# The first block moved into TensorE's loop with ten tables, two of its pairs of one-hot vectors made on ScalarE

**Trace summary.** One profiled execution on the slowest core, in us unless ns is written; L12 is line 12 of the kernel. 1 busy time (PEld: TensorE's weight loads), 2 busy tenths in 40 slices (PEclk: granted clock), 3 DMA queues, 4 the chain that ended last, 5 costly groups with the idle time before them and its releaser, 6 DMA issues.

```text
span 375.8 us, 14200 instructions
## 1 busy us (share of the span) xinstructions
PE 339.8 (90%) x6331; PEld 321.3 (85%) x6331; DVE 262.1 (70%) x501; ACT 104.0 (28%) x212; POOL 251.7 (67%) x267
## 2 busy tenths in 40 slices
PE   6557666999699999999999999999999999999996
PEld 6547565999588998899998998899889998899985
DVE  4999577698262995669784995679684995673121
ACT  3234322123130323222240233122241233122331
POOL 5788777777777777777777777777777677750000
PEclk9899989999698999999999999999999999999999
DMA  6956834243322243214423343314513343310000
GB/s 210 312 193 183 268 108 102 71 101 98 88 66 78 78 108 91 88 49 112 104 65 86 83 108 88 89 51 111 113 55 86 77 107 84 92 42 0 7 0 1
DMA packets 20130, 36.19 MB, mean 96 GB/s; under 512 B 6125, under 2 KB 9069, under 8 KB 20108
## 3 DMA queue, kind: packets, MB, share of 16 engines
q1 hardware_dynamic: 11788, 18.85, 18.1%
q0 software_dynamic: 8320, 17.06, 17.2%
HBM read 35.88 MB, written 0.01 MB: 96 GB/s over the span
## 4 chain that ended last, share of the span: by engine, by line
PE 82%; DVE 9%; issue 4%; ACT 3%; DMA 1%; SPq 0%; DVEq 0%
PE lk L330 18%; PE lk L332 18%; PE gm L365 14%; PE mx L389 12%; PE mx L399 8%; PE tp L343 7%; DVE onehot L567 5%; PE mx L385 3%; DVE table_lo L553 2%; ACT eT L486 2%; DMA idb<-in_id_columns_dram 1%; ACT featsT L493 1%; PE mx L376 1%; DVE gram_i L572 1%; ACT eT L475 0%
## 5 line engine op out<-in xcount | busy, mean ns | idle before, releaser
L308 POOL DMA_INDIRECT rows<-in_tbl_dram,ids_sb x260 | 250.9, 965 | 82.6 <-issue 75.9
L567 DVE TENSOR_SCALAR onehot<-idb,row_of 128x513 fp32r<-128x513 int32 x312 | 205.9, 739 | 22.3 <-PE lk L332 18.3
L330 PE MATMUL lk<-onehot,table_hi 128*128 128x256 f32 x624 | 155.9, 290 | 12.8 <-DVE table_lo L553 12.8
L332 PE MATMUL lk<-onehot,table_lo 128*128 128x256 f32 x624 | 151.5, 283 | 0.0
L330 PEld LDWEIGHTS lk<-onehot,table_hi 128*128 128x128 f32 x624 | 119.6, 192 | 13.9 <-issue 13.6
L332 PEld LDWEIGHTS lk<-onehot,table_lo 128*128 128x128 f32 x624 | 119.3, 191 | 0.2
L572 DVE STREAM_TRANSPOSE gram_i<-gm 128x864 f32<-128x864 f32 x16 | 17.3, 1083 | 73.5 <-PE gm L365 73.5
L475 ACT ACTIVATE eT<-lk 128x512 f32<-128x512 f32 x39 | 26.1, 670 | 153.4 <-PE lk L332 153.4
L365 PE MATMUL gm<-eT 128*27 128x27 f32 x4096 | 53.0, 194 | 15.5 <-issue 7.7
L365 PEld LDWEIGHTS gm<-eT 128*27 128x27 f32 x4096 | 43.9, 104 | 24.8 <-issue 21.9
L389 PE MATMUL mx<-featsT,weights 117*128 117x128 f32 x384 | 54.9, 280 | 1.0 <-ACT featsT L493 0.2
(11 more groups left out here) (26 smaller groups left out, 88.1 us busy)
## 6 DMA issues: line engine op xcount, KB each, us to landing
idb<-in_id_columns_dram SPq DMA_DIRECT2D x39, 258.0 KB
weights<-in_tbl_dram SPq DMA_DIRECT2D x10, 512.0 KB, 5.6
rows<-in_tbl_dram,ids_sb POOLq DMA_INDIRECT x260, 5.7
dT<-in_r_dense_features_dram SPq DMA_DIRECT2D x16, 64.0 KB
weights<-in_W_top_dram SPq DMA_DIRECT2D x1, 702.0 KB
weights<-in_W_top_dram SPq DMA_DIRECT2D x1, 512.0 KB, 3.8
h1T<-in_W_top_dram SPq DMA_DIRECT2D x1, 256.0 KB, 8.6
weights<-in_W_top_dram SPq DMA_DIRECT2D x1, 256.0 KB, 2.6
```

The costliest lines, as they stand in the source:

```text
L308: pool.indirect_dma_start(rows[t % T][:, x - NM0, :], None, tables[f], bass.IndirectOffsetOnAxis(ids_sb[:, t, f:f + 1], 0)).then_inc(rows_ ...
L330: pe.matmul(lk[q % 2][:, h, :], table_hi[:, j, c, :], onehot[q % 3][:, c, BS * h:BS * h + BS], start=(c == 0), stop=False)
L332: last_mm = pe.matmul(lk[q % 2][:, h, :], table_lo[:, j, c, :], onehot[q % 3][:, c, BS * h:BS * h + BS], start=False, stop=(c == VC - 1))
L567: dve.tensor_scalar(onehot[q % 3][:, c, 0:IDP * IDW], idb[n % 2][:, :, 0:IDW], row_of[:, c:c + 1], None, ALU.is_equal).then_inc(onehot_ok, 1)
```

**Old kernel.**

| | before |
|---|---|
| median of 3 runs | 376.3 us (375.81 to 377.29) |
| the profiled execution | 377.93 us, span 375.8 us |
| TensorE matmul busy | 339.8 us, 90% of the span |
| VectorE busy | 262.1 us, 70% |
| ScalarE busy | 104.0 us, 28% |
| GpSimd busy | 251.7 us, 67% |
| mean granted TensorE clock | 0.973 |

**Reference program.**

```python
e = stack([tbl_f[ids[:, f]] for f in range(26)], axis=1)      # 2048 x 26 x 128
sd = einsum('bfd,bd->bf', e, dense)                           # 26 products with the dense row
ss = einsum('bfd,bgd->bfg', e, e)
z = concatenate([dense, sd, ss[:, iu, ju], dense], axis=1)    # iu < ju: 325 pairs
h = maximum(z @ W_top1 + b_top1, 0)                           # 607 -> 512
h = maximum(h @ W_top2 + b_top2, 0)                           # 512 -> 256
y = h @ W_top3                                                # 256 -> 1
```

**Modification.** TensorE's first block becomes the first pass of the loop, with ten tables. Parts that have no tile before them stand under a branch (`pe.If(s > 0)`). The 39 transposes ahead are gone, and so are the gathers of two tables in the first two tiles. Pairs 2 and 4 of the first block get their one-hot vectors from ScalarE: the square of (row - id), then relu(1 - square). VectorE makes the pairs 0, 1 and 3. A semaphore counts the one-hot vectors of each buffer. SyncE's loads are put in another order.

```diff
-    NM0 = 8
-    WARM = 39
-    QUADS = [... for x in range(NM, F, QUAD)] + [list(range(NM0, NM))]
+    QUADS = [list(range(x, min(x + QUAD, F))) for x in range(NM, F, QUAD)]
+    BY_ACT = (2, 4)
...
 # SyncE
             load_ids(0, 1)
+            load_ids_for_act(0)
             load_table(2)
...
-            for j in range(RAW, NM0 + 1):
+            for j in range(RAW, NM):
                 load_table(j)
                 if j == 3:
-                    load_ids(0, 2)
-                if j == 5:
                     load_ids(0, 3)
+                if j == 4:
+                    load_ids_for_act(1)
                 if j == 7:
                     load_ids(1, 2)
...
 # TensorE
-            for _ in range(WARM):
-                pe.transpose(tp[0][:, 0, :], ident[:, :], ident[:, :])
-            first_block()
-            with pe.Fori(1, S) as s:
-                later_block(s)
-            end()
+            def any_block(s):
+                for q in range(PAIRS):
+                    look_up_pair(s, q)
+                    if q == 0:
+                        with pe.If(s > 0):
+                            turn_feats(T * s - 1, 1)
+                    else:
+                        turn(s, 0, q - 1)
+                with pe.If(s > 0):
+                    layer1(T * s - 1, 1)
+                gram(s, 0)
+                turn(s, 1, 0)
+                turn(s, 1, 1)
+                with pe.If(s > 0):
+                    layer2(T * s - 1)
+                turn(s, 1, 2)
+                turn_feats(T * s, 0)
+                turn(s, 1, 3)
+                pe.wait_ge(w1s_ok, 1)
+                pe.wait_ge(w1_in, 16)
+                layer1(T * s, 0)
+                gram(s, 1)
+                pe.wait_ge(w2_in, 16)
+                layer2(T * s)
+            with pe.Fori(0, S) as s:
+                any_block(s)
...
 # ScalarE
+            def compare_squares(j, chunks):
+                q = BY_ACT[j]
+                act.wait_ge(ida_in, 16 * (j + 1))
+                if q >= HOT:
+                    act.wait_ge(looked_up, q - HOT + 1)
+                for c in chunks:
...
+                    act.activation(square, ida[:, :, 0:IDW], ACT.Square, bias=row_of[:, c:c + 1],
+                                   scale=-1.0).then_inc(square_ok, 1)
+                    act.wait_ge(square_ok, n + 1)
+                    act.activation(onehot[q % HOT][:, c, 0:IDP * IDW], square, ACT.Relu, bias=1.0,
+                                   scale=-1.0).then_inc(onehot_ok[q % HOT], 1)
...
             table_high(1)
+            compare_squares(0, range(0, 4))
             table_high(2)
+            compare_squares(0, range(4, 6))
+            table_high(3)
+            compare_squares(0, range(6, 8))
+            looked_out(0, 0)
+            table_high(4)
+            table_high(5)
+            looked_out(0, 1)
+            items_out(0, 0)
+            compare_squares(1, range(0, 3))
+            table_high(6)
+            table_high(7)
+            looked_out(0, 2)
+            items_out(0, 1)
+            compare_squares(1, range(3, 8))
+            table_high(8)
+            looked_out(0, 3)
+            items_out(0, 2)
+            table_high(9)
+            looked_out(0, 4)
...
 # VectorE
-            for q in range(PAIRS0):
-                compare_ids(0, q)
-                table_low(2 * q)
-                table_low(2 * q + 1)
-            table_low(8)
-            compare_ids(1, 2)
-            features(0)
-            table_low(9)
+            compare_ids(0, 0)
+            # table_low(0), table_low(1)
+            compare_ids(0, 1)
+            # table_low(2) to table_low(5)
+            compare_ids(0, 3)
+            # table_low(6) to table_low(9), and the sum of W1's two dense parts
+            compare_ids(1, 2)
+            features(0)
```

More of the change, by code:

```diff
@@ L71, in dlrm_tower_kernel @@
     NM = len(LOOKED)
-    NM0 = 8
-    PAIRS, PAIRS0 = NM // 2, NM0 // 2
+    PAIRS = NM // 2
     RAW = 3
-    WARM = 39
-    RAW_AT = (0, 1, 2, 0, 1, 2, 0, 1, 2, 2)
+    HOT = 3
+    RAW_AT = (0, 1, 2, 0, 1, 2, 0, 1, 2, 0)
     RAW_COUNT = [RAW_AT[:j + 1].count(RAW_AT[j]) for j in range(NM)]
     order = slot_order(F)
-    assert PAIRS == 5 and PAIRS0 == 4 and ITEMS == 27
+    assert PAIRS == 5 and ITEMS == 27
     Z = F * (F + 1) // 2
@@ L88, in dlrm_tower_kernel, with made_with @@
     assert M1 == 4 and M2 == 2
[L92 to L109, removed]
+    QUADS = [list(range(x, min(x + QUAD, F))) for x in range(NM, F, QUAD)]
+    FILLS = len(QUADS)
+    assert FILLS == 4 and all(len(quad) == QUAD for quad in QUADS)
     MADE = (2, 0, 1, 3, 4)
-    for s in range(1, S):
-        pair_order += [(s, q) for q in MADE]
+    BY_ACT = (2, 4)
+    pair_order = [(0, q) for q in range(PAIRS) if q not in BY_ACT] + [(s, q) for s in range(1, S) for q in MADE]
     pair_at = {what: i for i, what in enumerate(pair_order)}
-    assert all(pair_at[s, q] == pairs_before(s) + MADE.index(q) for s in range(1, S) for q in range(PAIRS))
+    def made_with(s, q):
+        return len(range(q % HOT, PAIRS, HOT)) * s + q // HOT + 1
     MX = ("feats", "h1a", "h1b", "h2")
@@ L134, in dlrm_tower_kernel @@
         idb = [sb(f"idb{j}", [P, IDP, IDW + 1], int32) for j in range(2)]
-        rows = [sb(f"rows{j}", [P, F - NM0, D]) for j in range(T)]
+        ida = sb("ida", [P, IDP, IDW + 1], int32)
+        rows = [sb(f"rows{j}", [P, F - NM, D]) for j in range(T)]
         eT = sb("eT", [P, BS, PITCH])
@@ L140, in dlrm_tower_kernel @@
         row_of = sb("row_of", [P, VC])
-        onehot = [sb(f"onehot{j}", [P, VC, IDP * (IDW + 1)], fp32r) for j in range(3)]
+        onehot = [sb(f"onehot{j}", [P, VC, IDP * (IDW + 1)], fp32r) for j in range(HOT)]
         gram_i = sb("gram_i", [P, ITEMS, SLOT])
@@ L162, in dlrm_tower_kernel @@
         dense_in = [sem(f"dense_in{j}") for j in range(T)]
+        ida_in = sem("ida_in")
+        square_ok = sem("square_ok")
         raw_in = [sem(f"raw_in{j}") for j in range(RAW)]
@@ L170, in dlrm_tower_kernel @@
         y_out = sem("y_out")
-        rows_in = [[sem(f"rows_in{j}_{k}") for k in range(FILLS + 1)] for j in range(T)]
+        rows_in = [[sem(f"rows_in{j}_{k}") for k in range(FILLS)] for j in range(T)]
         pool_steps = sem("pool_steps")
@@ L176, in dlrm_tower_kernel @@
         row_of_ok = sem("row_of_ok")
-        gm_zero = sem("gm_zero")
         w1s_ok = sem("w1s_ok")
@@ L180, in dlrm_tower_kernel @@
         lo_ok = sem("lo_ok")
-        onehot_ok = sem("onehot_ok")
+        onehot_ok = [sem(f"onehot_ok{j}") for j in range(HOT)]
         looked_up = sem("looked_up")
@@ L200, in dlrm_tower_kernel @@
         w2 = weights[:, W2:W2 + M1 * N2].rearrange("p (k n) -> p k n", k=M1)
+        square = gram_i[:, :, :].rearrange("p g f -> p (g f)")[:, 0:IDP * IDW]
         w1d = h1T[:, :, :].rearrange("p m b -> p (m b)")
@@ L222, in load_ids @@
                 if n >= 2:
-                    sp.wait_ge(onehot_ok, VC * (n - 1))
+                    before, r = pair_order[n - 2]
+                    sp.wait_ge(onehot_ok[r % HOT], VC * made_with(before, r))
                 sp.dma_start(idb[n % 2][:, :, :].rearrange("p r w -> p (r w)"),
@@ L227, in load_ids, with load_ids_for_act @@
                              ).then_inc(idb_in[n % 2], 16)
+            def load_ids_for_act(j):
+                if j > 0:
+                    sp.wait_ge(onehot_ok[BY_ACT[j - 1] % HOT], VC * made_with(0, BY_ACT[j - 1]))
+                sp.dma_start(ida[:, :, :].rearrange("p r w -> p (r w)"), id_columns[0, BY_ACT[j], :].partition_broadcast(P)).then_inc(ida_in, 16)
             def load_dense(t):
@@ L264, in _ @@
             sp.dma_start(w1s, W_top1[0:D, :]).then_inc(w1s_in, 16)
+            raw_slot_free(sp, 8)
+            sp.dma_start(w2, W_top2.rearrange("(k p) n -> p k n", p=P)).then_inc(w2_in, 16)
+            raw_slot_free(sp, 9)
             sp.dma_start(w1, W_top1[D:D + Z, :].rearrange("(k p) n -> p k n", p=ZK)).then_inc(w1_in, 16)
-            load_table(9)
             load_ids(1, 0)
             load_ids(1, 1)
-            raw_slot_free(sp, 9)
-            sp.dma_start(w2, W_top2.rearrange("(k p) n -> p k n", p=P)).then_inc(w2_in, 16)
             load_ids(1, 3)
@@ L300, in _ @@
                     pool.sem_inc(pool_steps, 1)
-                for k in fills_of(t):
+                for k in range(FILLS):
                     if t >= T:
-                        pool.wait_ge(turned, fills_before(t - T, k) + 1)
+                        pool.wait_ge(turned, FILLS * (t - T) + k + 1)
                         pool.sem_inc(pool_steps, 1)
@@ L308, in _ @@
                         pool.indirect_dma_start(
-                            rows[t % T][:, x - NM0, :], None, tables[f],
+                            rows[t % T][:, x - NM, :], None, tables[f],
                             bass.IndirectOffsetOnAxis(ids_sb[:, t, f:f + 1], 0)
@@ L314, in _ @@
         def _(pe):
[L316 to L341, removed]
+            def look_up_pair(s, q):
+                if q != 1:
```

(123 more changed lines are left out.)

**Forecast.** TensorE was taken as the limit from the second block on, waiting for VectorE in the first. The sum was 376.3 + 8 (first block) - 4 (stalls) - 3 (clock) + 1 (branches) = 378.3 us, range 372 to 385.

**Outcome.** New time over old: 1.0212, so slower.

The changed kernel took 382.25 us (median of 4 runs, 381.66 to 383.53) against 376.06 us for the kernel before, a ratio of 1.0212, 95% interval 1.0155 to 1.0269. Its profiled execution took 382.29 us, with a span of 380.5 us.

What follows compares the result with a forecast made beforehand.

Steps and rivals of the forecast that it cites:

- The forecast of the first block, 8 us later: TensorE's first block: first Gram near 55 us instead of 43.3, block ends at 76 us instead of 68.0, plus 8 us.
- The last high table was put at 48 us: ScalarE in the first block: ten high tables, two pairs and copies, about 38 us from near 7 us, with some waiting.
- From the last high table to the end of TensorE's fifth pair: End of the first block's pairs: last high table at about 48 us, pair five ends on TensorE near 53 us.
- The stretch from there to the end of the block: First Gram to last layer-2 product: about 21 us instead of 24.7, W1 sum ready earlier, two instruction stalls may shrink.
- The forecast that the loop's first pass gives back 4 us of stalls and 3 us of clock: Second block, formerly the loop's first pass: about 4 us of stalls move into the first block; 3 us of clock return.
- The forecast that branches cost 1 us: Three branches in each loop pass: 0 to 0.2 us each, so 1 us or more over the kernel.
- The way to the other side, 373 us if ScalarE kept up: First block ends by 72 us and branches hide behind queued products: 376.3 + 4 - 7 = 373 us; faster 0.3.

**Why the prediction was right in its direction, and what it mis-sized.**

The forecast was 378.3 us in a range of 372 to 385, a little slower than before; 382.25 us were measured.

**The main cause.** The kernel became slower because two pairs of one-hot vectors were made on ScalarE. With all five pairs made on VectorE, and the loads of their ids moved to suit, it took 374.35 us, level with the kernel before (ratio 0.9975, interval 0.9933 to 1.0016), against 382.25 and 381.80 us for the change (1.0212 and 1.0134); its first block ended at 74.4 us and not at 81.5. By phases, the first block ended 13.45 us later than before, and of that about 7 us are these two pairs and about 7 us the rest of the change, the ten tables above all: with all pairs on VectorE and the first block as straight code too, the first block ended at 75.1 us against 68.0. VectorE then has one pair (5.33 us) and two low tables (2.3 us) more to do ahead of the first Gram. The dropped transposes and the new order of the loads are in that second part, and were not timed apart from it. Eight microseconds came back in the second block and 0.8 us behind it, so that the spans of the two traces differ by 4.7 us; by the medians the slowdown is 6.2 us.

**Why ScalarE was the wrong engine.** VectorE makes a chunk of a one-hot vector in one pass, 5.33 us for the eight of a pair (the forecast multiplied the mean of one and had 5.9). ScalarE needs two passes that wait for each other, and its queue runs in order, so the high tables stand behind them. The groups of the changed kernel, 0 to 82 us (busy us, mean ns of one | idle before):

```profile
L549 DVE TENSOR_TENSOR table_lo<-weights,table_hi 128x1024 fp32r<-128x1024 f32 x10 | 12.1, 1225 | 18.9 <-ACT table_hi L429 18.9
L444 ACT ACTIVATE gram_i<-ida,row_of 128x513 f32<-128x513 int32 x16 | 11.6, 722 | 3.8 <-DMA ida<-in_id_columns_dram 3.5
...
L447 ACT ACTIVATE onehot<-gram_i 128x513 fp32r<-128x513 f32 x16 | 10.1, 634 | 0.5
```

The 16 chunks took 1.43 us each from square to square, 11.4 us a pair, more than twice VectorE's 5.33. VectorE was freed of 10.7 us, and waited 18.9 us for high tables. Its last low table started at 51.35 us; in the kernel with all pairs on VectorE it started at 44.47 us.

The Trainium skill, "ScalarE: Activation LUTs", section "What ACT_TABLE_LOAD costs", gives 186 ns plus 0.833 ns an element for an ACTIVATE with immediate scale and bias, and 93 ns more with a per-partition operand: for 513 elements an estimate of 0.61 us for the relu and 0.71 us for the square. By that rule, the trace agrees within 4% (0.634 and 0.722).

**The forecast of the first block, 8 us later: too small by 5.** The engine and the chain were right; two terms were short. The last high table was put at 48 us and ended at 51.33. ScalarE's work ahead of it was not more than forecast, but its waits were: the forecast left about 3 us for them, and ScalarE sat idle 3.5 us until the ids of its first pair landed at 13.0 us, and 4.8 us for the table that landed at 32.2 us; a chunk also took 1.43 us where the forecast had 1.35. From the last high table to the end of TensorE's fifth pair the forecast had 5 us, and it took 8.1: the low table took 1.2 us and the pair 6.7 (52.73 to 59.4 us), most of it with the clock at its 1.2 GHz level. The granted clock was 0.50 from 52.7 to 58.6 us, after TensorE had waited for that pair, and 0.99 from there to 59.4 us; a product took 0.21 us before and 0.12 us behind that point. With all pairs on VectorE the last pair took 6.6 us (45.84 to 52.43), so the slow pair is not ScalarE's doing. So the first Gram came at 60.9 us and not at 55. The stretch from there to the end of the block, forecast as 21 us instead of 24.7, was 20.6, but not for the reason given that its instruction waits would shrink: the two longest were 2.06 and 1.16 us before, and 2.08 and 1.04 us after. What shortened it was not isolated.

**The forecast that the loop's first pass gives back 4 us of stalls and 3 us of clock: right, a little more.** The second block fell from 50.15 to 42.17 us. When the changed kernel's first block was made straight code again, and nothing else, its second block was 49.9 us long again, with waits called issue of 1.8 and 2.0 us. In time this is worth less than the 8 us of the traces: the ratio to the kernel before rose to 1.0292 from 1.0212 and 1.0134, and with all pairs on VectorE from 0.9975 to 1.0112, which is 3 to 6 us. Six packets of the instruction queue, 0.10 MB, stood in the second block in each of the three traces where the loop began there, and none in the three where it began with the first block and this was read. Behind those waits the granted clock had fallen. In the kernel before it was 1.00 from 90 to 96 us, with TensorE at work up to the wait of 2.50 us at 96.57 us; it was 0.56 from 99 to 105 us, near the 1.2 GHz level, and 1.00 again from 105 to 112 us. With the straight first block it was 1.00 from 100 to 110 us and 0.83 from 110 to 120 us, where its first wait stands; in the changed kernel it is 1.00 from 90 to 120 us. That the clock fell because of the waits is what the order of the rows suggests; it was not isolated.

The Trainium skill, "Runtime: NRT & Kernel Launch", section "Instruction fetch mechanics", says that code comes in 16 KiB blocks of 256 instructions by the sequencer's own DMA queue. By that rule, the trace agrees: a pass of the loop has about 790 matmuls and as many weight loads, 1,580 instructions, an estimate of 99 KiB, and six packets moved 0.10 MB. The same section of the Trainium skill also says that a taken branch to code outside a window of two blocks forces a fetch of the target, and it gives TensorE's instruction memory as 128 KiB, which a loop of 99 KiB would fit into. By the rule of two blocks, this case's trace differs: the loop's later passes, 99 KiB long by that estimate, brought no more packets of that queue and no wait called issue of more than 0.12 us on the chain.

**The forecast that branches cost 1 us: not seen.** No row stood behind that term. From the third block's to the seventh block's last layer 2 a block took 41.8 us before and 41.65 us after, with three branches in each pass. The remainder behind the second block was 0.8 us shorter, not longer.

**The sum.** Forecast were +8 - 4 - 3 + 1 = +2 us, and the traces have +13.45 - 7.98 - 0.8 = +4.7 us. The first block was 5.5 us worse than forecast, and the two other terms together 2.8 us better, so that the forecast of 378.3 us is as near as it is in part by luck: two errors of opposite sign.

**The way to the other side, 373 us if ScalarE kept up:** it did not. That the same kernel with all pairs on VectorE took about that time, 374.35 us, does not bear it out, since there the first block ended at 74.4 us and not by 72.

**What stays open.** Whether the 39 transposes that the change dropped were worth up to 3 us: with them back the kernel took 379.19 us, but its ratio to the kernel before, 1.0181 (1.0092 to 1.0270), is not apart from the change's. And the size of the slowdown itself, since the change measured 1.0212 the first time and 1.0134 the second.

**What to carry to other kernels.**

A mostly idle engine is not a free one when its queue also feeds the engine that it relieves: count what stands behind the new work in its order, here the high tables that VectorE waited 18.9 us for, beside the 10.7 us it was spared. Code cost time here where it first ran, so fold a first pass into the loop if the pass waits for data anyway: in the traces that shortened the second block by 8 us and made the first no longer, with either engine making the vectors, and in the times it was worth 3 to 6 us. When a change does two things, time them apart, since one paid for what the other lost.

**What the runs showed of the hardware that was not expected.**

In the first pass of a loop of about 1,580 TensorE instructions, a block took 50 us and not 42. In the three traces where the loop began with the second block, 3.7 to 4.4 us of that were two or three waits called issue, although TensorE was kept busy up to them (10.0 us of the 10 from 90 to 100 us in the changed kernel with a straight first block). The clock was lower behind the waits (0.56 from 99 to 105 us in the kernel before); how much of the rest it explains was not measured. A first pass that was also the first block had such waits too (1.04 and 2.08 us in the changed kernel), but was no longer for it than straight code. Branches on a register inside the loop, three a pass, cost nothing that the traces show: a block took 41.65 us with them and 41.8 us without.
